# Output product of cross-attention 0 as seven block products of 256 columns

**Profile.** One profiled execution on the slowest core, in us unless ns is written; L12 is line 12 of the kernel. 1 busy time (PEld: TensorE's weight loads), 2 busy tenths in 40 slices (PEclk: granted clock), 3 DMA queues, 4 the chain that ended last, 5 costly groups with the idle time before them and its releaser, 6 DMA issues. The chain is left out here.

```text
span 3770.4 us, 38854 instructions
## 1 busy us (share of the span) xinstructions
PE 3667.1 (97%) x14520; PEld 2008.3 (53%) x14520; DVE 1941.6 (51%) x3205; ACT 955.1 (25%) x1950; POOL 931.3 (25%) x844
## 2 busy tenths in 40 slices
PE   7999999999999999999999999999999999999998
PEld 5665555555555555544444566566656654444443
DVE  5775223222322322244444667555553357999995
ACT  3443222222222222211111255423222222000000
POOL 4554333333333333400000255311110010000000
PEclk9999999999999999999999999999999999999999
DMA  4001000000000000010000100010000000111111
GB/s 178 29 1 40 1 29 1 29 0 29 1 29 28 1 28 1 13 36 12 12 23 12 49 7 6 1 50 13 31 27 1 6 6 17 34 34 34 34 28 45
DMA packets 83574, 89.75 MB, mean 24 GB/s; under 512 B 28320, under 2 KB 59424, under 8 KB 82752
## 3 DMA queue, kind: packets, MB, share of 16 engines
q1 hardware_dynamic: 83392, 87.28, 7.6%
HBM read 83.07 MB, written 4.19 MB: 23 GB/s over the span
## 5 line engine op out<-in xcount | busy, mean ns | idle before, releaser
L1357 PE MATMUL pp<-HT,W 128*128 128x512 f32 (+2 forms) x3904 | 1327.3, 493 | 30.7 <-DMA HT<-x_T 14.0
L1357 PEld LDWEIGHTS pp<-HT,W 128*128 128x128 f32 (+1 forms) x3904 | 630.9, 190 | 626.0 <-issue 607.5
L1357 PE MATMUL ou<-W,OT 128*128 128x512 f32 x1920 | 852.2, 595 | 10.5 <-DVE X L1272 9.7
L1357 PEld LDWEIGHTS ou<-W,OT 128*128 128x128 f32 x1920 | 355.0, 190 | 436.9 <-issue 399.9
L1272 DVE TENSOR_TENSOR X<-X,ou 128x512 f32<-128x512 f32 x448 | 303.9, 682 | 441.6 <-PE ou L1357 441.5
L905 POOL TENSOR_TENSOR E<-E,small 128x512 f32<-128x512 f32 x256 | 264.6, 1055 | 1049.4 <-DVE small L1255 1049.4
L877 POOL TENSOR_TENSOR SW<-SW,AUX 128x512 f32<-128x512 f32 x160 | 203.7, 1273 | 549.8 <-ACT SW L936 549.7
L935 ACT ACTIVATE SW<-pp 64x512 f32<-64x512 f32 x224 | 123.0, 549 | 763.2 <-PE pp L1357 762.4
L1194 DVE TENSOR_TENSOR QT<-pp,AUX 128x512 f32<-128x512 f32 x128 | 88.5, 692 | 423.7 <-ACT SW L936 423.7
L1357 PEld LDWEIGHTS pp<-W,HT 128*128 128x128 f32 x2304 | 267.4, 192 | 17.0 <-issue 15.8
L1357 PE MATMUL pp<-W,HT 128*128 128x128 f32 (+1 forms) x2304 | 269.8, 275 | 0.0
(11 more groups left out here) (105 smaller groups left out, 3517.2 us busy)
## 6 DMA issues: line engine op xcount, KB each, us to landing
W<-cross_q SPq DMA_DIRECT2D x8, 1024.0 KB, 5.5
W<-cross_o SPq DMA_DIRECT2D x8, 1024.0 KB, 8.5
HT<-x_T SPq DMA_DIRECT2D x4, 1024.0 KB, 11.7
X<-x_tok SPq DMA_DIRECT2D x4, 1024.0 KB, 14.9
HT<-ctx_T SPq DMA_DIRECT2D x4, 1024.0 KB, 15.8
HT<-ctx_T SPq DMA_DIRECT2D x16, 256.0 KB, 4.9
out<-X SPq DMA_DIRECT2D x4, 1024.0 KB, 4.3
W<-w1T SPq DMA_DIRECT2D x7, 512.0 KB, 3.8
```

Of the source, the lines that this page charges most:

```text
L1357: ins = pe.matmul(ps, lhsT, rhs, start=i == 0, stop=i == len(pairs) - 1)
```

**Starting point.**

| what | value |
|---|---|
| time, median of three | 3771.81 us |
| the profiled execution's own time | 3772.26 us |
| its span in the profile | 3770.4 us |
| TensorE (PE) busy | 3667.1 us, 97% |
| VectorE (DVE) busy | 1941.6 us, 51% |
| GpSimd (POOL) busy | 931.3 us, 25% |
| ScalarE (ACT) busy | 955.1 us, 25% |
| mean granted TensorE clock | 0.996 of full speed |

**Computes.**

```python
def _L0_xattn_ref(query, key, value, position_ids, src_mask, Wq, Wk, Wv, Wo):
    # B = 32 sequences of 64 tokens; E = 512; H = 32 heads of D = 128; KVH = 8
    ...
    scores = jnp.where(mask == 0, jnp.float32(-1000000000.0), scores)
    attn = jax.nn.softmax(scores, axis=-1)
    x = jnp.einsum('bhqk,bhkd->bhqd', attn, v)
    x = x.transpose(0, 2, 1, 3).reshape(nb, q_len, H * D)
    return x @ Wo                                  # Wo: (4096, 512)
...
x = _layernorm(x + _L0_xattn_ref(x, ctx_4096, ctx_4096, pos_BxS2, mask, ...))
```

**Modification.** Step D of cross-attention 0 alone is written as a product of 2 x 2 blocks of 256 x 256. The heads' results give blocks `a`, the output weights blocks `b`. Seven block products, each of two token tiles and two chunks of the contraction (four matmuls of 256 columns), each go into one bank of the `ou` ring; three of them (the third, sixth and seventh) accumulate onto what the bank holds of two products earlier. VectorE forms four sums of `a` blocks per task behind C part 1, and reads seven banks instead of four. Two of the seven reads go into a buffer `held` (one per group, in place of `VB` and of unused halves of `VR`), which is added to three blocks of `X` once per group, ahead of the layer norm's statistics. GpSimd forms four sums of `b` blocks once per set, at group 0. The row sums and reciprocals of the unit scored just before a D (`tail`) are moved behind that D's second bank read. `VB` is set to zero again before its next use.

```diff
-        s.ou = self.use("ou", ("dve",), len(tiles))
+        last = self.steps[-2]
+        if last.kind == "B" and task.kind == CROSS0 and last.unit.task.kind == CROSS0:
+            last.unit.tail_late = True
...
+        s.ou = self.use("ou", ("dve",), 7 if task.kind == CROSS0 else len(tiles))
...
+        SUM = sb("SUM", [P, 7, 2, 256])
...
+        def held_of(group):
+            buf = VB[:, group, :] if group < 2 else VR[:, group - 2, 512:1024]
+            return buf.rearrange("p (i n) -> p i n", i=2)
+        def out_blocks(wo):
+            return [wo[:, 2 * c:2 * c + 2, h:h + 256] for c in range(2) for h in (0, 256)]
... GpSimd
+                if st.kind == "C" and st.unit.task.kind == CROSS0:
+                    task = st.unit.task
+                    if st.part == 0 and task.group == 0:
+                        b11, b12, b21, b22 = out_blocks(weights(CROSS0, task.wset)[3])
+                        pool.wait_ge(s_w[task.wset % 2], loaded[task.wset])
+                        if task.sub:
+                            pool.wait_ge(full["ou"], plan.set_done[task.wset - 1])
+                        pool.tensor_tensor(SUM[:, 4], b12, b11, ALU.subtract).then_inc(s_osw, 1)
+                        pool.wait_ge(s_osw, 4 * task.sub + 1)
+                        pool.tensor_tensor(SUM[:, 5], b22, SUM[:, 4], ALU.subtract).then_inc(s_osw, 1)
+                        pool.tensor_tensor(b12, b22, b12, ALU.subtract).then_inc(s_osw, 1)
+                        pool.wait_ge(s_osw, 4 * task.sub + 2)
+                        pool.tensor_tensor(SUM[:, 6], b21, SUM[:, 5], ALU.subtract).then_inc(s_osw, 1)
... VectorE
                     head(0)
                     head(1)
-                    tail(0)
-                    tail(1)
+                    if unit.tail_late:
+                        late_tail = unit
+                    else:
+                        tail(unit, 0)
+                        tail(unit, 1)
+                if st.kind == "C" and st.unit.task.kind == CROSS0 and st.part:
+                    ...
+                    a11, a21, a12, a22 = (OT[:, 2 * c:2 * c + 2, h:h + 256] for c in range(2) for h in (0, 256))
+                    dve.wait_ge(by_act["ou"], st.ou[-1].act)
+                    if n:
+                        dve.wait_ge(full["ou"], before(task).d[-1].n + 1)
+                    dve.tensor_tensor(SUM[:, 0], a21, a22, ALU.add).then_inc(s_osum, 1)
+                    dve.tensor_tensor(SUM[:, 2], a11, a21, ALU.subtract).then_inc(s_osum, 1)
+                    dve.wait_ge(s_osum, 4 * n + 1)
+                    dve.tensor_tensor(SUM[:, 1], SUM[:, 0], a11, ALU.subtract).then_inc(s_osum, 1)
+                    dve.wait_ge(s_osum, 4 * n + 3)
+                    dve.tensor_tensor(SUM[:, 3], a12, SUM[:, 1], ALU.subtract).then_inc(s_osum, 1)
+                if st.kind == "D" and st.task.kind == CROSS0:
+                    ...
+                    parts = (held, held, lower[:, :, 0:256], upper[:, :, 256:512], upper[:, :, 256:512],
+                             upper[:, :, 0:256], lower[:, :, 256:512])
+                    for k, (u, dst) in enumerate(zip(st.ou, parts)):
+                        dve.wait_ge(full["ou"], u.n + 1)
+                        if k in (1, 4):
+                            dve.wait_ge(by_dve["ou"], u.dve - 1)
+                        src = blocked(bank("ou", u)[:, :], 2)
+                        if k == 0 and task.sub == 0:
+                            dve.tensor_copy(dst, src).then_inc(by_dve["ou"], 1)
+                        else:
+                            dve.tensor_tensor(dst, dst, src, ALU.add).then_inc(by_dve["ou"], 1)
+                        if k == 1 and late_tail:
+                            tail(late_tail, 0)
+                            tail(late_tail, 1)
+                            late_tail = None
... VectorE, ahead of the statistics of the layer norm
+                    if st.stage == 1:
+                        at = st.group * TILES
+                        for t, h in ((0, 256), (2, 0), (2, 256)):
+                            dst = X[:, at + t:at + t + 2, h:h + 256]
+                            dve.tensor_tensor(dst, dst, held_of(st.group), ALU.add).then_inc(s_held, 1)
... TensorE
+                    if task.kind == CROSS0:
+                        b11, b12, b21, b22 = out_blocks(wo)
+                        pe.wait_ge(s_osw, 4 * task.sub + 4)
+                        pe.wait_ge(s_osum, 4 * (task.n - cross0_first) + 4)
+                        pairs = ((OT[:, 0:2, 0:256], b11), (SUM[:, 1], SUM[:, 5]), (OT[:, 2:4, 0:256], b21),
+                                 (SUM[:, 2], b12), (SUM[:, 0], SUM[:, 4]), (OT[:, 2:4, 256:512], SUM[:, 6]),
+                                 (SUM[:, 3], b22))
+                        for k, (u, (a, b)) in enumerate(zip(st.ou, pairs)):
+                            ps = take("ou", u)
+                            fresh = k not in (2, 5, 6)
+                            for i in range(2):
+                                for c in range(2):
+                                    ins = pe.matmul(ps[:, i * 256:(i + 1) * 256], a[:, c, i * P:(i + 1) * P], b[:, c, :],
+                                                    start=fresh and i == 0 and c == 0, stop=True,
+                                                    skip_group_check=True)
+                            ins.then_inc(full["ou"], 1)
+                        continue
```

More of the change, by code:

```diff
@@ L98, in __init__ @@
         self.ou = []
-        self.exp_late = False
+        self.exp_late = self.tail_late = False
 class Step:
@@ L639, in decoder_kernel @@
         s_chosen = sem("chosen_ready")
+        s_osum = sem("attention_output_sums_ready")
+        s_osw = sem("output_weight_sums_ready")
+        s_held = sem("held_sum_added")
+        s_vzero = sem("value_blocks_zeroed")
         s_dqq = sem("dq_codes_loaded")
@@ L906, in _ @@
                                            ALU.mult).then_inc(s_prob, 1)
+                if st.kind == "C" and st.unit.task.kind == CROSS0:
[11 more added lines that the diff above has]
+                        pool.tensor_tensor(SUM[:, 6], b21, SUM[:, 5], ALU.subtract).then_inc(s_osw, 1)
+                if st.kind == "F1" and st.task.first:
+                    pool.wait_ge(s_held, 3 * GROUPS)
+                    pool.memset(VB[:, :, :], 0.0).then_inc(s_vzero, 1)
                 if st.kind == "LS":
@@ L918, in make_vbd @@
                 r = unit.kbd
+                if unit.task.stage:
+                    act.wait_ge(s_vzero, 1)
                 read(act, "pp", unit.quarter.kv)
@@ L1146, in pieces, with tail @@
                     dequantise(p)
+            def tail(unit, i):
+                n = 2 * unit.n + i
+                blocks = 4 if unit.task.kind == CROSS1 else 8
+                dve.wait_ge(s_exp, n + 1)
+                dve.tensor_reduce(sums[:, n % 4, 0:blocks], blocked(E[:, n % 4, :], blocks), AX.X,
+                                  ALU.add).then_inc(s_sum, 1)
+                dve.wait_ge(s_sum, n + 1)
+                dve.reciprocal(rinv[:, n % 4, 0:blocks], sums[:, n % 4, 0:blocks]).then_inc(s_rinv, 1)
+            late_tail = None
             for st in steps:
@@ L1247, in head @@
                                           ALU.subtract).then_inc(by_dve["sc"], 1)
[L1249 to L1255, removed]
@@ L1257, in _ @@
                     head(0)
                     head(1)
-                    tail(0)
-                    tail(1)
-                if st.kind in ("D", "F4", "G2"):
+                    if unit.tail_late:
[4 more added lines that the diff above has]
+                if st.kind == "C" and st.unit.task.kind == CROSS0 and st.part:
+                    task = st.unit.task
+                    n = task.n - cross0_first
+                    a11, a21, a12, a22 = (OT[:, 2 * c:2 * c + 2, h:h + 256] for c in range(2) for h in (0, 256))
[8 more added lines that the diff above has]
+                    dve.tensor_tensor(SUM[:, 3], a12, SUM[:, 1], ALU.subtract).then_inc(s_osum, 1)
@@ new lines, in _ @@
+                if st.kind == "D" and st.task.kind == CROSS0:
+                    task = st.task
+                    at = task.group * TILES
+                    lower, upper = X[:, at:at + 2, :], X[:, at + 2:at + 4, :]
+                    held = held_of(task.group)
+                    dve.wait_ge(by_dve["ou"], st.ou[0].dve - 1)
+                    if task.first:
+                        dve.wait_ge(s_xn, TILES * GROUPS * task.stage - TILES * (GROUPS - 1))
+                    parts = (held, held, lower[:, :, 0:256], upper[:, :, 256:512], upper[:, :, 256:512],
[12 more added lines that the diff above has]
+                            tail(late_tail, 1)
+                            late_tail = None
+                elif st.kind in ("D", "F4", "G2"):
@@ L1281, in _ @@
                         dve.wait_ge(s_xn, TILES * st.n)
+                    if st.stage == 1:
[3 more added lines that the diff above has]
```

(2 more changed lines are left out.)

**After the run.** The edit saved 0.76% of the run time.

| what | before | after |
|---|---|---|
| time, median (lowest to highest) | 3771.39 us (3767.12 to 3772.89) | 3742.02 us (3741.92 to 3742.56) |
| ratio | | 0.9924, 95% interval 0.9911 to 0.9937 |
| span of the profiled execution | 3770.4 us | 3740.1 us |
| first value product to end of the last output product of cross-attention 0 | 375.64 to 1668.50, 1292.86 us | 373.20 to 1636.88, 1263.68 us |

The kernel is 29.4 us faster; 3722 us with a range from 3716 to 3736 was forecast. The missing 20 us lie inside the stage, which became 29.2 us shorter. What lies outside (2.4 us less ahead of it, 1.3 us more behind it) varies that much between runs. In the kernel before, the stage ends with its last output product at 1668.50 us, not near 1645 as said above.

What follows compares the result with a forecast made beforehand. TensorE, busy 97% of the span, was taken as the bound. From 3771.8 us, 51 us saved over 32 tasks, against 1 to 3 us allowed for GpSimd's sums, late adds and bank waits, gave 3722 us, range 3716 to 3736.

Steps and rivals of the forecast that it cites:

- The mechanism: Cross-attention 0 output product: TensorE bounds the kernel, so what leaves its queue leaves the end, if no new wait enters.
- main term: Output product on TensorE: 56 records of 256 columns take 12.2 us, not 13.79; 1.6 us saved per task, 51 us in all.
- narrow place: Two-bank ring of the output product: VectorE's adds free the banks just in time, both margins 0.2 to 0.3 us.
- the term for everything else: GpSimd's weight sums, eight times, the three late adds, four times, and small bank waits: 1 to 3 us allowed.
- idle stretch of some 4 us: VectorE behind a key rotation: four sums of about 0.69 us per task are placed where it idles some 4 us.
- one steady turn for all 32: Cross-attention 0 output products: the same saving of 1.6 us was taken in each of 32 tasks.
- The forecast of slower: VectorE over 1.6 us late to each task's first add; 2 us of waiting gives about 3785 us; chance 0.03.

**Why the forecast was too low by 20 us.**

The mechanism was right, and its main term too. TensorE bounds this stage; seven products of 256 columns were estimated at 12.2 us against 13.79, and took 12.14, so that 32 tasks hold 32 x 1.65 = 52.8 us of saving, where 51 was forecast. The forecast's narrow place was the ring of two PSUM banks through which the products go, with the row sums of the next scores moved behind VectorE's second read of it. It held, with 0.3 us to spare, where 0.2 to 0.3 was forecast. It was a real condition: with the row sums put back ahead of the reads, and nothing else changed, the kernel took 3787.44 us, slower than before.

The step that failed is the term for everything else: "1 to 3 us" for GpSimd's weight sums, the late adds and small bank waits, with VectorE's four sums taken at 0.69 us each in an idle stretch of some 4 us. In the profiles it is 52.8 - 29.2 = 23.6 us, in two parts. (A turn below is the time from the first output product of one task to that of the next, 39.80 us where nothing waits.)

The main cause is where GpSimd's weight sums were put, beside VectorE's sums: 13.1 us, of which 10.2 us is shown to be the meeting of the two. They meet once per set of heads, eight times: in the first turn and in seven more. The forecast took VectorE's sums at the 0.69 us of rows whose instructions read one operand from PSUM, which is also what the sums take alone (0.68 us), and GpSimd's sums by how seldom they come. But the new sums read both operands from SBUF, as GpSimd's do. When they meet, VectorE's take up to 1.75 us and GpSimd's 1.72 in place of 1.27. The four sums then last 6.1 us, more than the idle stretch, the query rotation on VectorE frees its bank late, and TensorE waits 1.22 us; the turn is 1.46 us longer, seven times, 10.2 us. With the weight sums moved behind the last output product of the set before, the same work cost nothing there: the turns fell to 39.80 us and the kernel to 3732.91 us. With VectorE's sums narrowed instead, which leaves out part of the product, and GpSimd's left alone, the turns fell as well and the kernel took 3730.52 us, so in these seven it isn't GpSimd's queue. The first turn lost 2.9 us (27.01 against 24.13 us from its first value product to its output product); that went to nothing when the first set's weight sums were moved too. Two of its waits (1.00 and 0.21 us) are for VectorE's query rotation, as in the seven, and one (0.94 us) is for GpSimd's rotation; how much of the 2.9 us is the meeting and how much GpSimd's longer queue, no run separates. The Trainium skill, "SBUF — State Buffer", section "Who interferes with whom", states that a VectorE instruction with two SBUF inputs contends with a GpSimd instruction that reads SBUF. The Trainium skill, on the same page in the section "Summary: rules for kernel authors", adds that the second of the two to issue blocks until the first has finished. This trace agrees: narrow sums of 16 columns took 1.2 us beside GpSimd's instructions, against 0.16 us, and ended with them. For the wide sums blocking of whole instructions is a little too strict: where both engines work back to back, VectorE's sums start 1.67 and 1.78 us apart, less than 0.68 + 1.27 = 1.95 us.

The second part is the end of the stage, 10.4 us (the turn from the third-last to the second-last product became 27.43 us instead of 20.32 where 1.65 less was due, so 8.8; and the second-last product lost its whole 1.65). The forecast took one steady turn for all 32. In the last set a layer norm stands between the scores and the third-last product, so VectorE's first reads of the ring come late and TensorE waits 3.94 us; and ahead of the second-last product there are no projections left to hide VectorE's sums, and TensorE waits 2.47 us. Both waits cost more than their length, since the first eight records after each ran at a granted clock of 0.53 and 0.57. With that layer norm put behind the product, alone, the kernel took 3739.84 us: the wait of 3.94 us was gone, 4.05 us fewer passed between the first and the last output product, and 1.7 us was handed on to the second-last product, which then waited 4.64 us for VectorE's sums. With the norm and all of GpSimd's weight sums moved together the stage lost 16.8 of the 23.6 us, and the kernel took 3726.63 us. The last 6.8 us then stand at the second-last product, in its wait of 4.6 us and the slow records behind it; how they could be hidden wasn't tried.

The forecast of slower, with VectorE late at the first read of the ring in each task, named the right place; the kernel escapes it by 0.3 us.

**What to carry to other kernels.**

When work is taken from the engine that bounds a kernel and paid for on two others, price the new instructions by rows with the same kind of operands, and look at what the third engine does in the same microseconds: VectorE's sums, and GpSimd's at another place, cost TensorE nothing in a steady turn; their meeting cost it 10.2 us. Price the first and last turns of a stage by themselves, since the work that hides the new steps is missing there. A shorter product also shortens the time in which its banks have to be read: with four products of 3.4 us each the row sums could stand ahead of the reads without a wait, with seven of 1.7 us they cost 45.4 us.

**What the runs showed of the hardware.**

- VectorE's additions of two 128x512 float32 operands from SBUF took 0.68 us alone and up to 1.75 us beside GpSimd's, and GpSimd's up to 1.72 us in place of 1.27; a VectorE rotation with one operand from PSUM took 0.69 us beside a GpSimd instruction of 1.27 us (1026.49 us).
- An idle time of 3.94 us on TensorE was followed by eight records at a granted clock of 0.53, 3.38 us for 1.73 us of work; so was a stretch with idle times of 0.87, 1.29 and 2.47 us and few matmuls between (0.57). In the kernel before, waits of 0.53, 0.87 and 1.29 us at the same place left the clock at 1.00.
- The start of a run moves by some 3 us, whatever the kernel: the second projection's 40 records took 6.33 us in three of the seven profiles and 4.70 in four; in two of these four the 24 records behind TensorE's wait for the mask's transfer (near 350 us) took 12.23 us in place of 10.54. The first value product of cross-attention 0 began between 372.8 and 376.0 us.
